# Router and q square sums as fp32 products on two column halves, with a new order of projections, start and tail

**Profile.** How to read it: one execution, slowest core, us unless ns; L and a number is a source line. 1 busy time by engine, 2 the same in 40 slices (tenths; PEclk the granted TensorE clock), 3 DMA queues, 4 the chain that set the end, 5 groups by cost and what they waited for, 6 DMA issues and landing times.

```text
span 1212.7 us, 29627 instructions
## 1 busy us (share of the span) xinstructions
PE 1166.7 (96%) x10176; PEld 1095.3 (90%) x10176; DVE 1018.3 (84%) x3529; ACT 783.3 (65%) x1829; POOL 543.0 (45%) x477
## 2 busy tenths in 40 slices
PE   3699999999999999999999999999999999999996
PEld 2499999999999999999999999999999999999996
DVE  3688888898888898888898888898888889888876
ACT  2576666676566676666777666677666677666663
POOL 4144543454443454453444454444454444444432
PEclk9799999999999999999999999999999999999999
DMA  5000000000000000000000000000000000000000
GB/s 166 12 13 22 22 20 3 22 22 22 22 22 2 22 22 22 22 22 2 22 22 22 22 22 7 17 22 22 22 22 10 13 22 22 22 21 11 2 11 18
DMA packets 28228, 25.86 MB, mean 21 GB/s; under 512 B 6640, under 2 KB 27536, under 8 KB 28080
## 3 DMA queue, kind: packets, MB, share of 16 engines
q1 hardware_dynamic: 27744, 23.83, 6.3%
q0 software_dynamic: 336, 0.14, 0.2%
HBM read 15.57 MB, written 8.39 MB: 20 GB/s over the span
## 4 chain that ended last, share of the span: by engine, by line
PE 94%; DVE 2%; ACT 2%; POOL 1%; DMA 1%; issue 1%; POOLq 0%; DVEq 0%; ACTq 0%
PE up_ps L282 11%; PE up_ps L284 10%; PE up_ps L283 10%; PE down_ps L282 9%; PE down_ps L284 7%; PE down_ps L283 7%; PE attn_ps L392 7%; PE attn_ps L378 7%; PE attn_ps L282 4%; PE attn_ps L283 4%; PE attn_ps L284 4%; PE attn_ps L364 3%; PE attn_ps L331 2%; PE attn_ps L366 2%; PE attn_ps L368 2%; PE attn_ps L343 1%
## 5 line engine op out<-in xcount | busy, mean ns | idle before, releaser
L1198 POOL TENSOR_TENSOR hid_lo<-relu,hid_hi 128x512 fp32r<-128x512 f32 x192 | 247.0, 1287 | 272.8 <-DVE hid_hi L1006 161.8
L1021 DVE SCALAR_TENSOR_TENSOR acc<-down_ps,route_w,acc 128x256 f32<-128x256 f32 x512 | 222.1, 476 | 20.8 <-PE down_ps L284 14.8
L282 PE MATMUL down_ps<-down_hi,hid_hi 128*128 128x256 f32 x768 | 230.3, 300 | 4.0 <-POOL hid_lo L1198 2.1
L282 PE MATMUL up_ps<-x_hi,up_hi 128*128 128x256 f32 x768 | 227.9, 297 | 1.5 <-ACT x_hi L667 1.2
L284 PE MATMUL down_ps<-down_hi,hid_lo 128*128 128x256 f32 x768 | 216.3, 282 | 0.0
L283 PE MATMUL down_ps<-down_lo,hid_hi 128*128 128x256 f32 x768 | 215.8, 281 | 0.0
L284 PE MATMUL up_ps<-x_hi,up_lo 128*128 128x256 f32 x768 | 214.4, 279 | 0.0
L283 PE MATMUL up_ps<-x_lo,up_hi 128*128 128x256 f32 x768 | 214.3, 279 | 0.0
L638 ACT ACTIVATE probs<-masked,neg_max,q_scale 128x333 f32<-128x333 f32 x256 | 168.5, 659 | 57.8 <-DVE neg_max L863 57.8
L678 ACT ACTIVATE relu_sb<-up_ps 128x512 f32<-128x512 f32 x192 | 113.5, 591 | 72.0 <-PE up_ps L284 72.0
L282 PEld LDWEIGHTS down_ps<-down_hi,hid_hi 128*128 128x128 f32 x768 | 144.8, 188 | 16.2 <-issue 14.1
(11 more groups left out here) (153 smaller groups left out, 2927.9 us busy)
## 6 DMA issues: line engine op xcount, KB each, us to landing
out<-acc SPq DMA_DIRECT2D x32, 256.0 KB, 2.2
x_first<-in_x SPq DMA_DIRECT2D x16, 256.0 KB, 2.8
w_stage<-in_x SPq DMA_DIRECT2D x16, 256.0 KB, 2.8
up_stage<-in_up_t SPq DMA_DIRECT2D x1, 1536.0 KB, 11.4
down_stage<-in_down_t SPq DMA_DIRECT2D x1, 1536.0 KB, 14.8
c_first<-in_ctx SPq DMA_DIRECT2D x16, 77.0 KB
w_stage<-in_ctx SPq DMA_DIRECT2D x16, 77.0 KB
mask_in<-in_mask SPq DMA_DIRECT2D x32, 9.6 KB, 2.5
```

Of the source, the lines that this page charges most:

```text
L282: nc.tensor.matmul(out_ap, s_hi, m_hi, start=first, stop=False)
L1021: nc.vector.scalar_tensor_tensor(acc[:, t, :], down_ps[:, (e + 1) % 2, t * D:(t + 1) * D], route_w[:, t, e:e + 1], acc[:, t, :], ALU.mult, ...
L1198: nc.gpsimd.tensor_tensor(hid_lo[:, p % HID_RING, :], relu2[:, p % 2, :], hid_hi[:, p % HID_RING, :], ALU.subtract).then_inc(hid_lo_done, 1)
```

**Starting point.**

| what | before |
|---|---|
| measured time, median of 3 runs | 1220.6 us (1220.33 to 1220.65) |
| the profiled execution | 1214.58 us, span 1212.7 us |
| mean granted TensorE clock | 0.993 of full speed |
| PE (TensorE matmul) busy | 1166.7 us, 96% of the span |
| PEld (weight load) busy | 1095.3 us, 90% |
| DVE (VectorE) busy | 1018.3 us, 84% |
| ACT (ScalarE) busy | 783.3 us, 65% |
| POOL (GpSimd) busy | 543.0 us, 45% |
| router products of one step, from 611.83 to 612.64 us | 0.81 us, 8 matmuls |
| q square sums of one step, from 609.37 us to the next work at 610.38 us | 1.01 us, 8 passes |

**Computes.**

```python
def _L0_xattn_ref(x, latents, mask, ...):          # x: context (77 rows), latents: normalized x
    xn = layernorm(x, ln_x_g, ln_x_b)
    ln = layernorm(latents, ln_l_g, ln_l_b)
    q = ln @ W_q
    kv = jnp.concatenate([xn @ W_kv, ln @ W_kv], axis=1)
    ...
    qn = rmsnorm(q, q_gamma) * SCALE               # needs the sum of squares of q per head
    kn = rmsnorm(k, k_gamma)
    sim = jnp.einsum('bhid,bhjd->bhij', qn, kn)
    ...                                            # mask, softmax
    out = jnp.einsum('bhij,bhjd->bhid', attn, v)
    ...
    return out @ W_out + b_out

def _route(x2d, gate_weight, gate_bias):
    logits = x2d @ gate_weight.T                   # the router's product, 8 columns
    scores = jax.nn.sigmoid(logits)
    ...                                            # best group, best two experts, weights

def _L0_ffn_ref(...):
    h = jnp.einsum('th,eih->tei', x, up_weights)
    r = jnp.maximum(h, 0.0)
    r2 = r * r
    routed = jnp.einsum('tei,ehi,te->th', r2, down_weights, cw)
    sh = jnp.maximum(x @ shared_up_weight.T, 0.0)
    shared = sh * sh @ shared_down_weight.T
    return (routed + shared).reshape(Bv, Sv, Hv)

x = x + _L0_xattn_ref(ctx_1024, _layernorm(x, axis=-1), ...)
x = x + _L0_ffn_ref(_layernorm(x, axis=-1), ...)
```

**Modification.**

- The q square sums and the router's products are issued as plain fp32 products on two halves of the output rows (64 stationary columns each, `COLUMN_TILES`), one after the other. The router reads a new unsplit copy of the normalized x (`x2_full`, written by ScalarE ahead of `x2_hi`) and the gate weights as loaded; the addition of partial logits on VectorE is gone, ScalarE's exponential reads the product directly.
- `project_out` stands behind the first K/V projection instead of the second; `transpose_x2` stands ahead of the last expert's down product; attn_low, the residual and the second layer norm come earlier among VectorE's instructions.
- The start: ten small loads become one packed load and two row loads, weights are loaded, split and awaited part by part, GpSimd makes the low parts of the down weights, batch 1's normalization moves forward, and TensorE runs 3 x 20 transposes whose results are not used (`keep_warm`).
- The tail: an order of its own for the last step and the feed-forward after it, and the last store in two halves.

```diff
+        QUART = 4
+        TILES = 2
 ...
+        TILE = P // TILES
+        COLUMN_TILES = [slice(i * TILE, (i + 1) * TILE) for i in range(TILES)]
+        WARM = 20
+        WQ, WKV, WOUT = slice(0, D), slice(D, 3 * D), slice(3 * D, 4 * D)
+        UP_COLS = [slice(i * F * P // QUART, (i + 1) * F * P // QUART) for i in range(QUART)]
+        DOWN_ROWS = [slice(i * F // QUART, (i + 1) * F // QUART) for i in range(QUART)]
 ...
+            sp.dma_start(vec[:], vectors).then_inc(vectors_in, DMA)
+            sp.dma_start(w_stage[:, :, WKV], w_kv.rearrange("(k p) n -> p k n", p=P)).then_inc(kv_in, DMA)
+            sp.dma_start(w_stage[:, :, WQ], w_q.rearrange("(k p) n -> p k n", p=P)).then_inc(q_in, DMA)
             load_mask(0)
-            sp.dma_start(w_stage[:, :, 0:D], w_q.rearrange("(k p) n -> p k n", p=P)).then_inc(weights_in, DMA)
-            sp.dma_start(w_stage[:, :, D:3 * D], w_kv.rearrange("(k p) n -> p k n", p=P)).then_inc(weights_in, DMA)
-            sp.dma_start(w_stage[:, :, 3 * D:4 * D], w_out.rearrange("(k p) n -> p k n", p=P)).then_inc(weights_in, DMA)
-            sp.dma_start(gate_stage[:], gate_t.rearrange("(k p) n -> p k n", p=P)).then_inc(weights_in, DMA)
+            sp.dma_start(gate_stage[:], gate_t.rearrange("(k p) n -> p k n", p=P)).then_inc(gate_in, DMA)
+            sp.wait_ge(kv_in, DMA)
             sp.dma_start(up_stage[:], up_t.rearrange("(k p) n -> p k n", p=P)).then_inc(up_in, DMA)
+            sp.dma_start(w_stage[:, :, WOUT], w_out.rearrange("(k p) n -> p k n", p=P)).then_inc(out_in, DMA)
+            load(1)
             sp.dma_start(down_stage[:], down_t.rearrange("(f p) n -> p f n", p=P)).then_inc(down_in, DMA)
-            load(1)
             load_mask(1)
 ...
-            store(B - 1)
-            sp.wait_ge(stored, B * DMA)
+            last = out[B - 1].rearrange("(t p) d -> p t d", p=P)
+            for t in range(T):
+                sp.wait_ge(acc_done, (B - 1) * ACC + ACC - T + t + 1)
+                sp.dma_start(last[:, t, :], acc[:, t, :]).then_inc(stored, DMA)
+            sp.wait_ge(stored, (B - 1 + T) * DMA)
 ...
+            def keep_warm(n):
+                for i in range(n):
+                    nc.tensor.transpose(down_ps[:, 0, 0:P], ident[:], ident[:])
 ...
                 for t in range(T):
                     for ft in range(FT):
-                        last = nc.tensor.matmul(attn_ps[:, 0, t * H + 2 * ft:t * H + 2 * ft + 2],
-                                                q_sq[:, ft, t * P:(t + 1) * P], head_sel[:], start=True, stop=True)
+                        for tile in COLUMN_TILES:
+                            last = nc.tensor.matmul(attn_ps[tile, 0, t * H + 2 * ft:t * H + 2 * ft + 2],
+                                                    q_sq[:, ft, t * P + tile.start:t * P + tile.stop], head_sel[:],
+                                                    start=True, stop=True)
 ...
-                        pe.wait_ge(logits_done, b)
+                        pe.wait_ge(exp_neg_done, b)
 ...
-            def router(b):
-
+            def router(b, first):
+
+                if first:
+                    pe.wait_ge(gate_in, DMA)
+                pe.wait_ge(x2_full_done, (b + 1) * FT)
                 pe.wait_ge(x2_hi_done, (b + 1) * FT)
-                pe.wait_ge(x2_lo_done, (b + 1) * FT)
                 for t in range(T):
                     for k in range(FT):
-                        rows = slice(t * P, (t + 1) * P)
-                        nc.tensor.matmul(attn_ps[:, 3, 2 * t * E:2 * (t + 1) * E], x2_hi[:, k, rows],
-                                         gate_parts[:, k, :], start=k == 0, stop=False)
-                        last = nc.tensor.matmul(attn_ps[:, 3, 2 * t * E:(2 * t + 1) * E], x2_lo[:, k, rows],
-                                                gate_parts[:, k, 0:E], start=False, stop=k == FT - 1)
+                        for tile in COLUMN_TILES:
+                            last = nc.tensor.matmul(attn_ps[tile, 3, t * E:(t + 1) * E],
+                                                    x2_full[:, k, t * P + tile.start:t * P + tile.stop],
+                                                    gate_stage[:, k, :], start=k == 0, stop=k == FT - 1)
                 last.then_inc(logit_ps, 1)
 ...
+                if experts:
+                    router(f, f_first)
                 ffn("up", 0)
-                if experts:
-                    router(f)
                 ffn("up", 1)
 ...
+                if not following:
+                    transpose_probs(b, 7)
+                    spread_inverse(b, following)
+                    for pair in range(4):
+                        probs_times_v(b, pair)
+                    ffn("down", 2)
+                    ffn("down", 3)
+                    project_out(b, 0, following)
+                    project_out(b, 1, following)
+                    ffn("down", 4)
+                    ffn("down", 5)
+                    transpose_x2(b)
+                    ffn("down", 6)
+                    ffn("down", 7)
+                    return
                 ffn("down", 2)
-                if following:
-                    transpose_ln(b + 1, experts)
+                transpose_ln(b + 1, experts)
                 ffn("down", 3)
                 transpose_probs(b, 7)
                 ffn("down", 4)
 ...
                 probs_times_v(b, 2)
                 probs_times_v(b, 3)
                 ffn("down", 5)
-                if following:
-                    project_kv(b + 1, 1)
-                    project_kv(b + 1, 2)
+                project_kv(b + 1, 1)
                 project_out(b, 0, following)
                 project_out(b, 1, following)
-                if following:
-                    project_kv(b + 1, 0)
-                    project_q(b + 1)
+                project_kv(b + 1, 2)
+                project_kv(b + 1, 0)
+                project_q(b + 1)
                 ffn("down", 6)
+                transpose_x2(b)
                 ffn("down", 7)
-                transpose_x2(b)
 
 
             pe.wait_ge(consts, 1)
+            keep_warm(WARM)
             transpose_ln(0, False)
+            keep_warm(WARM)
             pe.wait_ge(w_lo_done, 1)
             project_kv(0, 1)
             project_kv(0, 2)
             project_kv(0, 0)
+            pe.wait_ge(w_lo_done, 2)
             project_q(0)
+            keep_warm(WARM)
             steps(step)
+            router(B - 1, False)
             up(B - 1, 0, False, False)
-            router(B - 1)
 ...
             up(B - 1, 1, False, False)
             up(B - 1, 2, False)
+            up(B - 1, 3, False)
             for t in range(T):
                 down_shared(B - 1, t, False)
-            up(B - 1, 3, False)
+            up(B - 1, 4, False)
             down_expert(B - 1, 0, False)
             down_expert(B - 1, 1, False)
-            up(B - 1, 4, False)
-            down_expert(B - 1, 2, False)
-            down_expert(B - 1, 3, False)
             up(B - 1, 5, False)
-            for e in range(4, E):
+            for e in range(2, E):
 ...
+                    if not first:
+                        act.wait_ge(logit_ps, b)
+                        act.wait_ge(x2_lo_done, b * FT)
+                    nc.scalar.activation(x2_full[:, ft, :], bank, ACT.Copy).then_inc(x2_full_done, 1)
                     nc.scalar.activation(x2_hi[:, ft, :], bank, ACT.Copy).then_inc(x2_hi_done, 1)
 ...
             def router_exp(b, first):
-                act.wait_ge(logits_done, b + 1)
+                act.wait_ge(logit_ps, b + 1)
                 if not first:
                     act.wait_ge(router_step, (b - 1) * ROUTER_STEPS + 1)
-                nc.scalar.activation(exp_neg[:], logits[:], ACT.Exp, scale=-1.0).then_inc(exp_neg_done, 1)
+                nc.scalar.activation(exp_neg[:], attn_ps[:, 3, 0:T * E].rearrange("p (t e) -> p t e", t=T),
+                                     ACT.Exp, scale=-1.0).then_inc(exp_neg_done, 1)
 ...
-                if first:
-
-                    act.wait_ge(up_in, DMA)
-                    split_hi(1, up_hi[:], up_stage[:])
                 k_high(b, first)
+                if experts:
+                    router_exp(f, f_first)
                 ffn(0)
                 if first:
                     act.wait_ge(down_in, DMA)
-                    split_hi(2, down_hi[:], down_stage[:])
-                if experts:
-                    router_exp(f, f_first)
+                    for rows in DOWN_ROWS:
+                        split_hi(down_hi[:, rows, :], down_stage[:, rows, :])
                 ffn(1)
                 softmax(b, 0, first)
                 softmax(b, 1, first)
 ...
-            act.wait_ge(weights_in, 4 * DMA)
-            nc.scalar.activation(gate_parts[:, :, 0:E], gate_stage[:], ACT.Copy)
-            split_hi(0, w_hi[:], w_stage[:])
-            act.wait_ge(vectors_in, 10 * DMA)
+            act.wait_ge(kv_in, DMA)
+            split_hi(w_hi[:, :, WKV], w_stage[:, :, WKV])
```

(156 more changed lines are left out.)

36 lines of the change are left out of this document (16 added, 20 removed).

**Predicted.** The prediction took TensorE to bound the kernel between its ends, from 90 to 1180 us, but not at the ends. Start, middle and tail summed to 1220.6 - 14 - 6 - 5 = 1195.6, said as 1196 us, 8 in 10 between 1185 and 1207.

**Effect.** The kernel now needs 1.6% less time.

| what | before | after |
|---|---|---|
| measured time, median | 1220.46 us (1217.22 to 1220.65) | 1199.34 us (1198.25 to 1201.83) |
| ratio to before | | 0.9836, 95% interval 0.9812 to 0.986 |
| the profiled execution | 1214.58 us, span 1212.7 us | 1198.25 us, span 1196.5 us |
| start of the q square sums of the second step | 66.23 us | 54.78 us |
| start of those of the last step | 1151.75 us | 1140.21 us |

A forecast was written before the change was run, and what follows sets the result against it.

The forecast's parts named there:

- The start, forecast at 14 us: Kernel start: first projection about 8 us earlier, 6.4 us less low-part subtraction, some given back; sum about -14 us.
- the 6.4 us for the low-part subtractions: Start, before the first scores: up weights' low parts quartered, down weights' moved to GpSimd; 4.17 + 3.27 - 1.04 = 6.4 us less.
- 8 were forecast: Start: first normalization needs only x and the K/V weight split goes first, so the first projection comes about 8 us earlier.
- The middle, forecast at 6 us: Steps between the ends: cheaper visit and moved transposes save about 0.2 us a batch, 31 batches, -6 us.
- only a change of TensorE's own work counts: From 90 to 1180 us: TensorE is busy 1088.41 of 1090.00 us; waits the new order removes are already near zero.
- the forecast 0.2 us a step: Middle: net TensorE saving per batch from half-width passes, one return less and one more around the moved transposes.
- not 45: Middle: each half-width pass of the new visit was taken at about 45 ns, 1.45 us for the visit.
- The tail, forecast at 5 us: Kernel end: expert products between last projections, earlier up products and a store in halves recover about 5 us of TensorE idling.
- The way to a slower kernel: Middle: x2_full's ScalarE copies and slow half passes add 1.3 us a batch, losing 40 us, about 1242 us; slower: 0.03.

**Why the prediction was right about the time and wrong about the middle.**

**The time.** 1196 us was forecast, between 1185 and 1207; 1199.3 was measured. The gain came from the two ends. By the traces the start gave 11.5 us, the tail 4.7 us and the thirty steps in the middle 0.1 us: 16.2 us where 25 were forecast. That the time came so close is in part luck. The forecast was taken off a median of 1220.6 us, and the profiled execution of the kernel before took 1214.6; this made up for 6 of the 9 us by which the terms were too large. With the old start put back alone the kernel took 1212.6 us, with the old tail put back alone 1206.5 us.

**The start, forecast at 14 us.** The mechanism was right: the chain no longer begins with ten small loads of which the last landed at 14.6 us, and the first projection starts at 11.75 us instead of 20.61. The mis-sized term is the 6.4 us for the low-part subtractions of the feed-forward weights, of which only a small part was to come back. Up to the first q square sums 9.4 us were gained where 8 were forecast; from there to those of the second step only 2.1 us (33.77 instead of 35.84). The three quarters of the up weights' low part, moved behind the first masks, took 5.91 us together where the one ahead of them took 0.95, while GpSimd made the low part of the down weights beside them. At 0.95 us each they would have taken about 3 us less.

**The middle, forecast at 6 us: the step that failed.** It was "only a change of TensorE's own work counts" there, argued from TensorE being busy 1088 of 1090 us. TensorE's work did get cheaper, by more than the forecast 0.2 us a step. The visit of q square sums and router takes 1.03 us for 32 passes, 32 ns each and not 45, and the first scores come about 0.8 us earlier in a step. With VectorE relieved, TensorE ran without a gap at 35.64 us a step, 0.5 us less than the 36.16 of the kernel before. But a usual step of the changed kernel takes 36.20 us. Right behind TensorE stood a second chain: the projected keys, their squares on ScalarE, the sums on VectorE, GpSimd's `k_scale`, then VectorE's work without a gap up to the masks, ScalarE's softmax and copies, and the transposes of probabilities on TensorE. In one step of each trace, the fourth of these transposes stood 14.70 us behind the q square sums before and stands 14.34 behind them now, when ScalarE's copy lets them start. So of the 0.8 us only 0.36 are left there. TensorE loses 0.35 us waiting (611.05 to 611.52 us, where 0.12 is the normal spacing) and 0.07 us in these transposes, and another 0.14 us in the transposes of the next x. These are the 0.56 us between 35.64 and 36.20: with VectorE relieved TensorE's instructions are earlier at these places and at no others. The rest goes in 0.11 us entering the half-width visit, 0.09 us in slower up products behind the first scores, and differences of 0.04 us and less.

That TensorE sets the pace before, and the second chain after, is shown by three runs. With the visit at full width, 0.69 us more TensorE work a step, the step grew by 0.02 us, TensorE was busy without a gap and the masks waited for it. With half of VectorE's additions for two experts left out, the changed kernel fell to 1182.8 us and 35.64 us a step; the same cut in the kernel before changed nothing, 1218.0 against 1218.2 us. A fourth run shows only that the order on VectorE can set the pace: with the next layer norm moved behind the first masks a step took 37.05 us, with the same work on TensorE.

**The tail, forecast at 5 us.** 4.7 us in the traces. From the last q square sums to the end TensorE is busy 48.55 us instead of 49.05 and idle 7.7 us instead of 11.9: as forecast, idle time went, not work. With the old tail put back alone the kernel took 7.1 us more, with the granted clock down to 0.70 in one stretch of the tail.

**The way to a slower kernel**, added ScalarE copies and slow half passes for 1.3 us a step, did not come: behind the copies ScalarE still waits 0.17 us for TensorE's transposes of k, and the half passes are the cheap part.

**What stays open.** The medians differ by 21.1 us and the two profiled spans by 16.2. The time of the kernel before goes with its mean granted clock: in the two later series the executions at 0.991 to 0.993 took 1214.9 to 1216.9 us and those at 0.986 to 0.990 took 1218.2 to 1221.3. The kernel before has no trace at such a clock, but the same kernel with half of the last two experts' additions left out has one (0.990), and leaving them out changed no time: its tail took 63.5 us instead of 60.9, with two stretches of 3.4 us at half clock, and its start 0.9 us more. So a part of the 21.1 us is probably a lower clock in the tail of some executions before; why it falls in some and not in others is open. Why an up product behind the first scores became slower by 4 ns is open too.

**What to carry to other kernels.**

An engine that is busy 99.9% is the limit only until its work shrinks: before pricing a saving there, measure for the next chain how long after a common event its last link arrives, and when TensorE needs it. Here that room was about 0.35 us at the one place where TensorE came to wait, against 0.8 us saved. It bounds the gain from above and does not promise it: the rest was lost further on, and the usual step became no shorter. A saving on TensorE then pays once the next engine is relieved too: halving four additions of 0.48 us on VectorE brought 16.5 us, and the same brought nothing before. At the start and in the tail, where TensorE was not the limit, the gain was read from the chain of waits and from TensorE's idle time, and came to 11.5 of 14 and 4.7 of 5 us forecast.

**What the runs showed of the hardware that was not expected.**

- A VectorE operation on 128x2 elements (the `var` of the next layer norm) took 1171 ns on average, where the same form takes 169 ns at another place (L959). In one step it ran from 602.00 to 603.17 us and ended as GpSimd's subtraction did:

```profile
600.59 1.30 POOL L1236 TENSOR_TENSOR x_res<-x_first,bout_row 128x512 f32<-128x512 f32 x1
601.86 1.29 POOL L1262 TENSOR_TENSOR hid_lo<-relu,hid_hi 128x512 fp32r<-128x512 f32 x1
```

  With less work on VectorE it started 0.14 us before the end of one of GpSimd's operations, ahead of the next, and took 174 ns. The delay shows as busy time, not as a wait. By the Trainium skill, SBUF — State Buffer, section "SBUF: two separate sides", a GpSimd operation and a VectorE operation that is in a two-port mode or has two inputs in SBUF take the same pair of ports, whichever starts first holds it for its whole instruction, and the other blocks. The times agree: `var` ended with GpSimd's subtraction, and at the start three VectorE subtractions beside GpSimd's took 5.91 us instead of about 2.9. Whether `var` runs in a two-port mode no run shows.
- Column halves make short fp32 passes cheap: 32 ns against 100 ns at full width (1.03 us for 32 passes, 1.72 us for 16 in the full-width run). The entry costs: from the transposes of k to the visit it is 0.68 us, against 0.57 us before the change and 0.59 us in the full-width run. By the Trainium skill, TensorEngine Tiling (Array Packing), section "Key Properties", changing the tiling mode drains TensorE, while different tiles load and multiply in parallel; both agree with these numbers.
- Sixty idle transposes did not hold the clock through step 0. The first projections went at 0.23 us a product from the second on. Before, with TensorE idle 3.4 us ahead of them, the products went at 0.43 us up to 24.5 us and at 0.23 behind that, although the profile shows no lower clock there. No run has the idle transposes alone, so their share in the start's gain is not shown. From 22.9 to 39.9 us the granted clock was 0.50 (1.2 GHz) all the same, as it was from 31.3 to 48.4 us before.
- The clock can fall again in the tail: with the old tail behind the new middle it was 0.70 from 1180 to 1190 us and the tail took 64.1 us instead of 60.9. It is no property of that combination alone: the kernel before with half of the last two experts' additions left out had 0.84 from 1180 to 1200 us and a tail of 63.5 us.
